# Toeplitz rows of a convolution kernel laid side by side in memory, on eight cores

### What is the reference?

```
x = x + conv31x31_depthwise(group_norm(x)) + bias     # x: 32 x 192 x 56 x 56, float32
x = x + conv11x11_depthwise(group_norm(x))            # taps of 11x11 made from 4 points per plane
```

### What does the change do?

The rows of all matrices of a set lie side by side for each output row. Before, the order in memory and in the on-chip buffers was matrix, row, cell (4 elements: two output parities, high and low); now it is row, output parity, matrix, part in the padded arrays, with the taps and the sums of the first filter in arrays of their own. A window of rows is one run in memory and one in each partition. A matmul's stationary operand now reads its 112 columns at 2 x (number of matrices) elements from each other, where it read them 2 elements (8 bytes) apart: 128 bytes for the taps, 160 for the sums, 72 for the second filter. The stores of the laid taps are eight DMAs for each part of the channels instead of four. The load of the bias is issued by ACT's queue instead of SyncE's.

```diff
-        self.period = (K + self.margin) * self.cell
-        self.padded = self.L * self.period + self.margin * self.cell
+        self.rows = K + 2 * self.margin
...
-        padded1 = nc.dram_tensor("padded1", [C, 2, f1.padded], F32)
-        padded2 = nc.dram_tensor("padded2", [C, 2, f2.padded], F32)
+        padded1_taps = nc.dram_tensor("padded1_taps", [C, 2, f1.rows * f1.D * f1.cell], F32)
+        padded1_sums = nc.dram_tensor("padded1_sums", [C, 2, f1.rows * f1.sums * f1.cell], F32)
+        padded2 = nc.dram_tensor("padded2", [C, 2, f2.rows * f2.L * f2.cell], F32)
...
-            return rows1[:, :, 0:ROWS * f1.cell].rearrange("p l (r e) -> p e r l", e=2)[:, part]
+            return laid_taps1[:, 0:ROWS * f1.D * f1.cell].rearrange("p (r k e) -> p e r k", k=f1.D, e=2)[:, part]
...
-                        src = bass.AP(padded, m * (2 * f.padded) + e * f.padded + k0 * f.period
-                                      + (lo - HB * q + f.pad + first) * f.cell,
-                                      [[f.cell, rows], [f.period, k1 - k0], [1, (hi - lo) * f.cell]])
-                        slabs = target[2 * (HB * q + first) + e:2 * HB * (q + 1):2, :].rearrange("p (k n) -> p k n", n=f.slab)
-                        sp.dma_start(slabs[:, :, lo * f.cell:hi * f.cell].bitcast(F32), src).then_inc(landed, 16)
+                        src = bass.AP(padded, ((2 * m + e) * f.rows + lo - HB * q + f.pad + first) * width,
+                                      [[width, rows], [1, (hi - lo) * width]])
+                        held = target[2 * (HB * q + first) + e:2 * HB * (q + 1):2, lo * width:hi * width]
+                        sp.dma_start(held.bitcast(F32), src).then_inc(landed, 16)
...
+                for padded, laid, k in ((padded1_sums, laid_sums1, f1.sums), (padded1_taps, laid_taps1, f1.D)):
+                    width = k * f1.cell
+                    for half in range(2):
+                        at = (f1.margin + half * ROWS) * width
+                        size = (ROWS if half == 0 else ROWS_LAST + f1.margin) * width
+                        for e in range(2):
+                            start = QUARTER * (2 * half + e)
+                            sp.dma_start(padded[c0:c1, e, at:at + size], laid[start + c0:start + c1, 0:size]).then_inc(padded1_stored, 16)
...
-            sp.wait_ge(bias_zeroed, 1)
-            sp.dma_start(bias_all[0:M], bias.rearrange("(o c) -> o c", o=1).to_broadcast([M, C])).then_inc(bias_landed, 16)
...
+            act.wait_ge(bias_zeroed, 1)
+            act.dma_start(bias_all[0:M], bias.rearrange("(o c) -> o c", o=1).to_broadcast([M, C])).then_inc(bias_landed, 16)
...
+                def columns(tile, pitch, at, held):
+                    return bass.AP(tile, at + 2 * k + part, [[pitch, P], [2 * held, M]])
+
                 if is_first(n) and k < f1.D:
-                    return bass.AP(toep1_taps, k * f1.slab + part, [[f1.D * f1.slab, P], [2, M]])
+                    return columns(toep1_taps, f1.D * f1.slab, 0, f1.D)
```

More of the change, by code:

```diff
@@ L343, in conv_norm_kernel @@
         spare = raw[:, 2:X_RING, :].rearrange("p g n -> p (g n)")
-        row_period = (2 * HB - 1) * f1.cell
-        AT_SUMS1 = f1.L * row_period
+        LAID_ROWS = 2 * HB - 1
+        AT_LAID_SUMS = LAID_ROWS * f1.D * f1.cell
+        AT_SUMS1 = LAID_ROWS * f1.L * f1.cell
         assert AT_SUMS1 + ROWS * 2 * f1.sums <= 2 * CH * RUN
@@ L348, in conv_norm_kernel @@
         AT_PADDED2 = AT_WORK1 + ROWS * 2 * f1.D
-        AT_WORK2 = AT_PADDED2 + f2.padded
+        AT_WORK2 = AT_PADDED2 + f2.rows * f2.L * f2.cell
         AT_SUMS2 = AT_WORK2 + K2 * 2 * f2.D
@@ L353, in conv_norm_kernel, with taps1_part, sums1_part @@
         assert AT_TEMPS + 8 * K2 + 2 * K2 * K2 <= (X_RING - 2) * CH * RUN
-        rows1 = spare[:, 0:AT_SUMS1].rearrange("p (l n) -> p l n", l=f1.L)
+        laid_taps1 = spare[:, 0:AT_LAID_SUMS]
+        laid_sums1 = spare[:, AT_LAID_SUMS:AT_SUMS1]
         work1 = spare[:, AT_WORK1:AT_PADDED2].rearrange("p (r d) -> p r d", d=f1.D)
         sums1 = spare[:, AT_SUMS1:AT_SUMS1 + ROWS * 2 * f1.sums].rearrange("p (r d) -> p r d", d=f1.sums)
-        def rows1_part(part):
-            return rows1[:, :, 0:ROWS * f1.cell].rearrange("p l (r e) -> p e r l", e=2)[:, part]
+        def taps1_part(part):
+            return laid_taps1[:, 0:ROWS * f1.D * f1.cell].rearrange("p (r k e) -> p e r k", k=f1.D, e=2)[:, part]
+        def sums1_part(part):
+            return laid_sums1[:, 0:ROWS * f1.sums * f1.cell].rearrange("p (r k e) -> p e r k", k=f1.sums, e=2)[:, part]
         both = slice(0, 2 * QUARTER)
         padded2_tile = spare[both, AT_PADDED2:AT_WORK2]
-        rows2 = padded2_tile[:, 0:f2.L * f2.period].rearrange("p (l r o e) -> p e r o l", l=f2.L, o=2, e=2)
+        rows2 = padded2_tile.rearrange("p (r o l e) -> p e r o l", l=f2.L, o=2, e=2)
         work2 = spare[both, AT_WORK2:AT_SUMS2].rearrange("p (k o d) -> p k o d", o=2, d=f2.D)
@@ L478, in load_x, with load_toeplitz @@
                     sp.dma_start(raw_part(h, part), dram_part(x, h, part)).then_inc(x_landed[h], 16)
-            def load_toeplitz(m, f, padded, k0, k1, target, landed, bands=range(BANDS)):
+            def load_toeplitz(m, f, padded, k, target, landed, bands=range(BANDS)):
+                width = k * f.cell
                 for q in bands:
@@ L485, in load_toeplitz @@
                     for e in range(2):
-                        src = bass.AP(padded, m * (2 * f.padded) + e * f.padded + k0 * f.period
-                                      + (lo - HB * q + f.pad + first) * f.cell,
-                                      [[f.cell, rows], [f.period, k1 - k0], [1, (hi - lo) * f.cell]])
-                        slabs = target[2 * (HB * q + first) + e:2 * HB * (q + 1):2, :].rearrange("p (k n) -> p k n", n=f.slab)
-                        sp.dma_start(slabs[:, :, lo * f.cell:hi * f.cell].bitcast(F32), src).then_inc(landed, 16)
+                        src = bass.AP(padded, ((2 * m + e) * f.rows + lo - HB * q + f.pad + first) * width,
+                                      [[width, rows], [1, (hi - lo) * width]])
+                        held = target[2 * (HB * q + first) + e:2 * HB * (q + 1):2, lo * width:hi * width]
+                        sp.dma_start(held.bitcast(F32), src).then_inc(landed, 16)
             def load_first_sums(k):
-                load_toeplitz(k, f1, padded1, f1.D, f1.L, toep1_sums[:, k % T_RING, :], toep1_sums_landed[k % T_RING])
+                load_toeplitz(k, f1, padded1_sums, f1.sums, toep1_sums[:, k % T_RING, :], toep1_sums_landed[k % T_RING])
             def load_first_taps(k):
-                load_toeplitz(k, f1, padded1, 0, f1.D, toep1_taps[:], toep1_taps_landed)
+                load_toeplitz(k, f1, padded1_taps, f1.D, toep1_taps[:], toep1_taps_landed)
             def load_second(k, bands=range(BANDS)):
@@ L500, in load_second @@
                 target = toep2[:, b, :] if b < T_RING else toep1_sums[:, 0, (b - T_RING) * f2.block:(b - T_RING + 1) * f2.block]
-                load_toeplitz(k, f2, padded2, 0, f2.L, target, toep2_landed[b], bands)
+                load_toeplitz(k, f2, padded2, f2.L, target, toep2_landed[b], bands)
             def store(h, c0=0, c1=CH):
@@ L521, in _ @@
                 load_x(h)
[L523 to L527, removed]
+            sp.wait_ge(rows_zeroed, 2)
+            for padded, laid, k in ((padded1_sums, laid_sums1, f1.sums), (padded1_taps, laid_taps1, f1.D)):
+                width = k * f1.cell
+                for e in range(2):
+                    start = QUARTER * (2 + e)
+                    sp.dma_start(padded[:, e, 0:f1.margin * width], laid[start:start + C, ROWS * width:(ROWS + f1.margin) * width]
+                                 ).then_inc(lead_stored, 16)
             sp.wait_ge(w1_lo_ready, 2)
             store_taps1(0, T_RING)
-            sp.wait_ge(padded1_stored, 16 * 4)
-            sp.wait_ge(lead_stored, 16 * 2)
+            sp.wait_ge(padded1_stored, 16 * 8)
+            sp.wait_ge(lead_stored, 16 * 4)
             sp.wait_ge(toep1_sums_zeroed[0], 1)
@@ L539, in _ @@
             load_first_sums(1)
-            sp.wait_ge(bias_zeroed, 1)
-            sp.dma_start(bias_all[0:M], bias.rearrange("(o c) -> o c", o=1).to_broadcast([M, C])).then_inc(bias_landed, 16)
-            sp.wait_ge(padded1_stored, 16 * 8)
+            sp.wait_ge(padded1_stored, 16 * 16)
             def load_next_sums(n):
@@ L637, in taps_11x11 @@
                         step(nc.gpsimd.tensor_tensor(taps2[:], hat_part[:], taps2[:], ALU.add))
-            nc.gpsimd.memset(rows1[:, :, ROWS * f1.cell:row_period], 0.0).then_inc(rows_zeroed, 1)
+            for laid, k in ((laid_sums1, f1.sums), (laid_taps1, f1.D)):
+                nc.gpsimd.memset(laid[:, ROWS * k * f1.cell:], 0.0).then_inc(rows_zeroed, 1)
             nc.gpsimd.memset(toep1_sums[:, 0, :].bitcast(F32), 0.0).then_inc(toep1_sums_zeroed[0], 1)
@@ L677, in _ @@
                 if n == 2:
```

(23 more changed lines are left out.)

### What did one profiled run look like?

One profiled execution on the slowest core, in us unless ns is written; L12 is line 12 of the kernel. 1 busy time (PEld: TensorE's weight loads), 2 busy tenths in 40 slices (PEclk: granted clock), 3 DMA queues, 4 the chain that ended last, 5 costly groups with the idle time before them and its releaser, 6 DMA issues.

```text
span 570.2 us, 9900 instructions; the slowest of 8 cores (554.0 to 570.2 us)
## 1 busy us (share of the span) xinstructions
PE 443.1 (78%) x3240; PEld 422.5 (74%) x3240; DVE 417.8 (73%) x526; ACT 271.3 (48%) x406; POOL 366.7 (64%) x229
## 2 busy tenths in 40 slices
PE   0062869777868798997987995987969996985883
PEld 0062869777868788997987995977969996974662
DVE  2780874676676588669878986878888866787884
ACT  7340354235436566165267555165465626745430
POOL 7685374437642776837947797377587794545663
PEclk9997878777897899898997997998998997997998
DMA  7499996679697799889987789786882985135522
GB/s 188 87 143 167 209 181 122 127 161 173 143 208 136 149 174 203 168 152 225 189 163 129 153 217 182 166 162 152 178 179 51 230 166 116 25 70 137 143 88 85
DMA packets 137095, 86.88 MB, mean 152 GB/s; under 512 B 78308, under 2 KB 135140, under 8 KB 135604
## 3 DMA queue, kind: packets, MB, share of 16 engines
q1 hardware_dynamic: 136788, 86.24, 75.2%
q10 hardware_dynamic: 256, 0.00, 0.0%
HBM read 75.10 MB, written 11.11 MB: 151 GB/s over the span
## 4 chain that ended last, share of the span: by engine, by line
SPq 21%; PE 20%; DVE 14%; issue 14%; DMA 13%; POOL 12%; ACT 5%; POOLq 1%; DVEq 0%; ACTq 0%
PE acc L1090 20%; SPq L490 18%; DMA toep_taps<-padded 10%; POOL xt L663 3%; DVE x_lo L928 3%; POOL xt L656 3%; DVE xt L909 2%; POOL raw L670 2%; DVE acc L943 2%; POOL xt L660 2%; DMA raw<-x 2%; SPq L517 2%; ACT x_hi L728 2%; DVE x_lo L923 1%; POOL xt L661 1%
## 5 line engine op out<-in xcount | busy, mean ns | idle before, releaser
L1090 PE MATMUL acc<-x_hi,toep_sums 128*112 128x224 f32 (+2 forms) x1032 | 192.3, 288 | 75.1 <-DVE x_lo L923 37.2
L1090 PEld LDWEIGHTS acc<-x_hi,toep_sums 128*112 128x112 f32 x1032 | 164.9, 196 | 81.1 <-issue 79.8
L670 POOL TENSOR_TENSOR raw<-yt,raw 128x896 f32<-128x896 f32 x48 | 133.6, 2784 | 62.1 <-DVE yt L954 62.1
L1090 PE MATMUL acc<-x_hi,toep_taps 128*112 128x224 f32 (+1 forms) x768 | 143.2, 291 | 32.2 <-DMA toep_taps<-padded 32.2
L1090 PEld LDWEIGHTS acc<-x_hi,toep_taps 128*112 128x112 f32 x768 | 127.3, 206 | 33.7 <-issue 33.7
L1090 PE MATMUL acc<-x_lo,toep_sums 128*112 128x224 f32 (+2 forms) x516 | 148.8, 288 | 0.0
L928 DVE TENSOR_TENSOR x_lo<-xt,x_hi 128x1536 fp32r<-128x1536 f32 (+1 forms) x48 | 106.9, 2228 | 13.4 <-ACT x_hi L728 13.4
L1090 PE MATMUL acc<-x_hi,toep 128*112 128x448 f32 x360 | 106.5, 367 | 11.7 <-DVE x_lo L923 6.8
L1090 PE MATMUL acc<-x_lo,toep_taps 128*112 128x192 f32 (+1 forms) x384 | 111.6, 291 | 0.0
L656 POOL TENSOR_TENSOR xt<-xt 128x960 f32<-128x960 f32 x22 | 49.6, 2253 | 93.1 <-DVE xt L909 92.5
L1090 PEld LDWEIGHTS acc<-x_lo,toep_sums 128*112 128x112 f32 x516 | 101.3, 196 | 0.6
(11 more groups left out here) (80 smaller groups left out, 425.4 us busy)
## 6 DMA issues: line engine op xcount, KB each, us to landing
toep_sums<-padded SPq DMA_DIRECT2D x48, 230.0 KB
toep_sums<-padded SPq DMA_DIRECT2D x48, 195.0 KB
toep_taps<-padded SPq DMA_DIRECT2D x48, 184.0 KB
raw<-x SPq DMA_DIRECT2D x8, 1008.0 KB, 7.7
toep_taps<-padded SPq DMA_DIRECT2D x48, 156.0 KB
toep_sums<-padded SPq DMA_DIRECT2D x48, 155.0 KB
out<-raw SPq DMA_DIRECT2D x7, 1008.0 KB, 5.8
toep_taps<-padded SPq DMA_DIRECT2D x48, 124.0 KB
```

The lines of the kernel that those rows point to most:

```text
L670: nc.gpsimd.tensor_tensor(rows, y_tile(n).rearrange("p (j h e) -> p h j e", h=HB, e=2), rows, ALU.add).then_inc(residual_added, 1)
L1090: last = nc.tensor.matmul(dst, matrix(n, w, part), src[:, cols].rearrange("p (j b) -> p j b", b=B), start=(m == matrices[0][0] and part == ...
```

### How fast was the old version?

| | before |
|---|---|
| median of 3 runs | 569.26 us (568.14 to 570.8) |
| span of the profiled execution, slowest core | 570.2 us |
| PE busy | 443.1 us, 78%, 3240 matmuls |
| PE weight loads busy (they overlap the matmuls) | 422.5 us, 74% |
| DVE busy | 417.8 us, 73% |
| GpSimd busy | 366.7 us, 64% |
| ACT busy | 271.3 us, 48% |
| SyncE's DMA queue | 136788 packets, 86.24 MB, 75.2% of 16 engines |
| packets under 512 bytes, under 2 KB, all | 78308, 135140, 137095 |

### What was expected?

Where first filters run alone, a loop through memory (48 tap matmuls, eight issues, landing) was the bound. Tap waits 22 us plus start 6 us, less a few returning as DVE and GpSimd waits: about 24 off 569.26, 545 us, range 528 to 620.

### What happened to the run time?

Slower: a run takes 45.0% more time than it did.

The kernel after took 824.35 us (median of 4 runs, 824.3 to 825.17) against 569.88 us for the kernel before beside it (568.14 to 570.8): a ratio of 1.4499, with a 95% interval of 1.4442 to 1.4556. The change costs 254.5 us.

What follows compares the result with a forecast made beforehand.

Steps and rivals of the forecast that it cites:

- The way to the slower side: First filter's matmuls: TensorE's read of stationary columns 128 and 160 bytes apart halves; kernel near 720 us; slower with 0.31.
- The step that failed: TensorE's stationary reads: slowing like ACT's strided write held less likely than not, being another engine's, with columns already not packed.
- The size of the slow case: First filter: 2592 matmuls take 110 ns more each, 285 us, partly hidden by PE's 127 us idle; near 720 us.
- The gain of the rest: Whole kernel: shorter tap waits and earlier second job, less some returning waits, about 24 us off 569.26.
- The landings of the taps: PE's waits for taps: packets 16 to 20 times longer shrink each landing to about 2 us, gaining 22 of 32.2 us.
- Cheaper stores and an early bias: At the start, SyncE's queue: second job starts about 10 us earlier, of which the next taps let some 6 through.

### Why was the prediction wrong?

The forecast was 545 us with a range of 528 to 620, and the kernel took 824.35. The way to the slower side was named, with a chance of 0.31 for slower and a time of 720 us.

**The step that failed** was the judgement that TensorE's reads of far-apart stationary columns would probably cost nothing. They are the main cause of the whole outcome: the kernel before with only the distance of the stationary columns changed, from 8 bytes to 160, 128 and 72, took 824.06 us, the time of the kernel after to 0.3 us. The prediction had the two facts for it. The matmuls of the first filter ran at the pace of their weight loads (110 ns for 192 and 224 columns alike), so that anything that slows a load slows the kernel; and ACT's writes 496 bytes apart took 2.1 ns an element against 0.87 packed. It set the second aside because it was a write of another engine and because the columns were already not packed. The second reason was the weak one: at 8 bytes the columns are not packed either, and yet the step comes only beyond it. At 8 bytes a matmul came every 107 ns, at 16 bytes every 206. The first reason was weak too. ACT's own row answers to the change: the same 640 elements, now written 8 bytes apart, took 0.76 us in the kernel after, 1.2 ns each, where they had taken 1.35 us (start us, duration us, what):

```profile
9.65 0.76 ACT L794 ACTIVATE raw<-raw 128x640 fp32r<-128x640 f32 x1
```

The Trainium skill states a threshold for this, in "SBUF — State Buffer", under "Specifications (TRN2)": lines of 16 bytes, at least two hits in one for full bandwidth, and a penalty for each access that crosses to a new one. The trace agrees for TensorE's weight loads as far as the runs go: 107 ns at two columns in 16 bytes, 206 at one. No distance between 8 and 16 bytes was run. In "TensorE: Matmul & The Clock Gate", under "LDWEIGHTS (loading the stationary operand)", the time of a load is its columns divided by 1.2, in ns; for 112 columns that is an estimate of 93 ns, near the 107 of the kernel before, and far below the 199 to 280 measured for the first filter once the columns stood 128 and 160 bytes apart.

**The size of the slow case** was wrong as well, in several terms. It said: 110 ns more for each of 2592 matmuls, 285 us, of which PE's idle time of 127 us hides some, and a kernel near 720 us. These terms do not give 720: 443 us of PE's work and 285 more are 728 before any idle time, and PE's first matmul came only at 33 us. Measured, the taps paid 92 ns (107 to 199), 106 us in all; the sums, at 160 bytes, paid 173 ns (107 to 280), 249 us in all. That is 355 us at the full clock. But by a count in the trace of the kernel before, some 365 of the first filter's matmuls had run at the lower level of TensorE's clock (1.2 GHz, a granted clock of 0.50), where they came 187 ns apart already; they paid about 80 ns less each, 29 us. PE's busy time so grew by 326 us, and its idle time fell from 127 us to 53 and hid 74 of them, which leaves the 252 between the two profiled spans (254.5 between the medians). With the sums read 128 bytes apart instead, the kernel took 704.07 us. That this lies close to the 720 is luck in part, as the step per matmul was 92 ns and not 110, and the sum was not added up right.

**The gain of the rest** was forecast as 24 us off 569, and with everything changed but the reads the kernel took 543.2 us beside 564.38 for the one before, 21 us less. That the two are close is luck in part, for the terms were sized wrongly. The landings of the taps were to shrink from 4 to 9 us to about 2 and to give 22 us of the wait for them; one still took 8.38 us, and the wait fell by 12.4, from 32.2 to 19.8. The same bytes in 6.5 times fewer packets made the DMA engines only 17% less busy. Cheaper stores and an early bias were to start the second job 10 us earlier, of which 6 would get through; its matmuls on the taps started 11 us earlier, at 55.62 us instead of 66.66, but by earlier issues (6.1 us) and a shorter landing (4.5), and the bias was not on that path. How much of them got through was not shown. And PE's busy time fell from 443.1 to 432.1 us with the same matmuls, as fewer of them ran at the lower clock level (some 220 of the first filter's instead of 365): a term that the forecast did not have.

**Where this gain went** in the kernel after: it is hidden whole. That kernel and the one with only the reads changed end within 0.3 us of each other, since PE, busy 94% of the span, waits for no landing of taps in either.

### What carries over to other kernels?

When a layout is chosen for the DMA's sake, work out what it does to the engine that reads the buffer most often: here a DMA writes each matrix once, and TensorE loads it three times. Where matmuls of 192 to 224 moving columns come at the pace of the weight load, keep neighbouring fp32 stationary columns 8 bytes apart, as 16 bytes already cost the double; where they stream 448 columns, the slower loads are nearly hidden at 64 and 72 bytes (203 and 205 ns between matmuls, about 200 before), and not at 48 (233). And if a rule that is seen on one engine would price the change at ten times its gain (285 us against 24 here), the distance of the operands is to be tried on the engine in question before the layout is built: one changed access pattern in the old kernel gives the answer.

### What did the runs show of the hardware?

The time between matmuls of the first filter, as set by the weight load of 112 fp32 columns, by the distance of the columns: 107 ns at 8 bytes (at a granted clock of 1.00), 206 at 16, 211 at 32, about 219 at 96 and 206 at 112, 199 at 128, 217 at 136 and 152, 210 at 144, 280 at 160. For the second filter, whose matmuls came about 200 ns apart at 8 bytes: 233 at 48, 203 at 64, 205 at 72. That 160 bytes cost a further step while 144 and 152 do not was not expected and is not explained.

The pace of the slow loads did not depend on TensorE's clock. Two windows of the kernel after, in both of which it works on the sums (busy us and instructions of PE, PEld, DVE, ACT, POOL, then the granted clock, the DMA share, GB/s):

```profile
40.00:50.00 10.00, 10.00 (x37) 10.00 (x37) 3.96 (x4) 4.58 (x5) 8.23 (x5) 1.00 0.75 172
310.00:320.00 10.00, 10.00 (x37) 10.00 (x37) 4.15 (x5) 4.86 (x11) 7.61 (x5) 0.57 0.62 136
```

37 matmuls each, at a granted clock of 1.00 (the level of 2.4 GHz) and of 0.57 (mostly at 1.2 GHz). The mean clock was 0.77 in the kernel after and 0.99 when the sums were read 128 bytes apart. So the low clock came with the 280 ns pace, and it did not cause it. At 8 bytes it is otherwise. Here are weight loads of the kernel before on the taps, in a stretch at a granted clock of 0.50, the level of 1.2 GHz:

```profile
103.13 0.49 PEld L1090 LDWEIGHTS acc<-x_hi,toep_taps 128*112 128x112 f32 x2
103.50 0.30 PEld L1090 LDWEIGHTS acc<-x_lo,toep_taps 128*112 128x112 f32 x1
103.69 0.49 PEld L1090 LDWEIGHTS acc<-x_hi,toep_taps 128*112 128x112 f32 x2
```

Three take 0.56 us, 187 ns each, against 107 at 1.00. The taps of the kernel after, 128 bytes apart, came every 199 ns at 0.50 (325 to 328 us). So at the lower level the wide distance cost 12 ns a matmul, and at the higher one 92.
